# A decoder layer on eight cores: another order of the loads and of all calls

## The diff under test

The scratch `growth` of the position tables lies in the context's buffer `vctx` instead of the output buffer `oT`; so the first context load waits for the tables, and the first product with v (`times_v`) no longer does. The loads are issued in another order, and so are the calls of GpSimd, ScalarE, TensorE and VectorE. The calls themselves and their arithmetic are the same. Of the call lists the diff shows all of SyncE's, and of the others the beginning or the end; lines left out are marked.

```diff
-        growth = oT
...
         vctx = sb("vctx", [P, TT, KT, P])
+        growth = vctx
...
                 after(sp, ev_ready, TT * s)
+                sp.wait_ge(tab_pool, 3)
                 sp.dma_start(vctx[:], ctxT[s]).then_inc(ctx_ld[s], 16)
...
             load_x(0)
+            load_x(1)
             load_params()
-            load_x(1)
             load_constants()
+            load_weight("r")
+            load_positions()
+            load_weight("k")
+            load_weight("v")
+            load_x(2)
             load_lnb()
-            load_weight("r")
+            load_weight("g")
+            load_x(3)
             load_lnw()
+            load_wo()
             load_lora()
-            load_positions()
-            load_x(3)
-            load_weight("k")
-            load_x(2)
-            load_weight("v")
-            load_weight("g")
+            load_ctx(PREFIX)
+            load_ctx(MAIN)
+            load_ffn_bias()
             load_base()
-            load_ctx(PREFIX)
-            load_wo()
-            load_ffn_bias()
-            load_ctx(MAIN)
             load_up()
...
             position_tables()
             decayed_queries(0)
+            add_ln_bias(0)
+            decayed_queries(1)
+            decayed_keys(0)
+            product(0, 0)
+            product(0, 1)
+            product(0, 2)
             inverse_root(0, 2)
-            decayed_queries(1)
+            add_ln_bias(1)
             inverse_root(0, 3)
...
             tables()
-            scan_tables()
             evacuate("r", 0, 0)
             evacuate("r", 0, 1)
+            scan_tables()
             queries(0)
...
             add_wkv(3)
+            transpose_mid(2)
             lora_down(3)
-            ffn_base(3)
-            transpose_mid(2)
             keep_warm(2)
             ffn_lora(2)
+            ffn_base(3)
             transpose_mid(3)
...
-                    dve.wait_ge(tab_pool, 3)
                     after(dve, y_full, n - 1)
...
             parameter_tables()
+            decay_rate()
             shift_difference(0)
             shift_difference(1)
             mix("r", 0)
-            decay_rate()
             mix("k", 0)
+            mix("v", 0)
             row_stats(0, 2)
             row_stats(0, 3)
             moments(0, 2)
             add_eps(0, 2)
+            keys_to_tokens(0)
+            moments(0, 3)
+            mix("g", 0)
+            values_to_tokens(0)
             normalise(0, 2)
-            mix("v", 0)
-            moments(0, 3)
             add_eps(0, 3)
-            mix("g", 0)
+            times_v(0, 0)
...
```

More of the change, by code:

```diff
@@ L477, in _ @@
             decayed_queries(0)
+            add_ln_bias(0)
[4 more added lines that the diff above has]
+            product(0, 2)
             inverse_root(0, 2)
-            decayed_queries(1)
+            add_ln_bias(1)
             inverse_root(0, 3)
[L481 to L487, removed]
+            add(0, 1)
             product(0, 3)
@@ L490, in _ @@
             product(0, 4)
-            add(0, 1)
-            add_ln_bias(3)
+            decayed_keys(1)
+            product(1, 0)
             shift_difference(2)
-            product(1, 0)
             shift_difference(3)
@@ L497, in _ @@
             product(1, 2)
-            product(1, 3)
+            add_ln_bias(3)
             add(0, 2)
@@ L501, in _ @@
             add(0, 4)
+            product(1, 3)
             product(1, 4)
+            ones_matrix()
             add(1, 1)
-            add(1, 2)
[L505 to L512, removed]
+            product(2, 0)
+            decayed_keys(2)
+            product(2, 1)
+            product(2, 2)
+            inverse_root(1, 0)
+            decayed_queries(2)
+            add(1, 2)
             decayed_keys(3)
             inverse_root(2, 0)
+            product(2, 3)
+            add(1, 3)
             product(2, 4)
@@ L517, in _ @@
             add(2, 1)
+            product(3, 0)
+            product(3, 1)
+            product(3, 2)
+            decayed_queries(3)
             add(2, 2)
-            ones_matrix()
-            product(3, 0)
+            inverse_root(1, 1)
+            add(2, 3)
+            add(2, 4)
+            inverse_root(2, 1)
             later_terms(0)
[L522 to L526, removed]
             product(3, 3)
-            inverse_root(2, 1)
-            add(2, 4)
             add(3, 1)
@@ L545, in _ @@
             later_terms(3)
-            inverse_root(3, 2)
             own_term(3)
             numerator(3)
+            add_ffn_bias(2)
+            inverse_root(3, 2)
             inverse_root(3, 3)
-            add_ffn_bias(2)
             add_ffn_bias(3)
@@ L744, in _ @@
             scale_k(0, 1)
+            scale_k(0, 2)
             evacuate("v", 0, 0)
-            scale_k(0, 2)
+            scale_k(0, 3)
+            evacuate("v", 0, 1)
             keys(0)
-            evacuate("v", 0, 1)
-            scale_k(0, 3)
+            values(0)
             scale_k(0, 4)
-            values(0)
             evacuate("g", 0, 0)
             evacuate("g", 0, 1)
+            scale_k(1, 0)
             evacuate_xnT(2)
-            scale_k(1, 0)
             fetch_states(0, 0)
@@ L758, in _ @@
             fetch_states(0, 1)
-            keys(1)
             fetch_states(0, 2)
-            fetch_states(0, 3)
             scale_k(1, 1)
@@ L764, in _ @@
             scale_k(1, 2)
+            fetch_states(0, 3)
+            keys(1)
+            evacuate("r", 1, 1)
             scale_k(1, 3)
@@ L767, in _ @@
             scale_k(1, 4)
-            evacuate("r", 1, 1)
-            decay_table()
-            queries(1)
             fetch_states(1, 0)
+            fetch_states(1, 1)
             evacuate("k", 1, 0)
-            fetch_states(1, 1)
             evacuate("k", 1, 1)
             scale_k(2, 0)
+            queries(1)
+            fetch_states(1, 2)
             scale_k(2, 1)
             scale_k(2, 2)
-            fetch_states(1, 2)
             fetch_states(1, 3)
             scale_k(2, 3)
+            scale_k(2, 4)
+            keys(2)
             evacuate("v", 1, 0)
-            keys(2)
             evacuate("v", 1, 1)
-            scale_k(2, 4)
             values(2)
@@ L788, in _ @@
             fetch_states(2, 1)
-            later_exp(0)
             scale_k(3, 0)
@@ L793, in _ @@
             fetch_states(2, 3)
-            keys(3)
             scale_k(3, 2)
             scale_k(3, 3)
+            keys(3)
             values(3)
+            later_exp(0)
             queries(3)
             fetch_states(3, 0)
+            fetch_states(3, 1)
             scale_k(3, 4)
-            fetch_states(3, 1)
+            evacuate("g", 1, 0)
+            later_exp(1)
             fetch_states(3, 2)
-            later_exp(1)
             fetch_states(3, 3)
-            evacuate("g", 1, 0)
             evacuate("g", 1, 1)
@@ L808, in _ @@
             normalise(2, 2)
+            decay_table()
             later_exp(2)
@@ L813, in _ @@
             normalise(2, 3)
-            fetch_colsum()
             own_logs(3)
@@ L817, in _ @@
             own_exp(3)
+            fetch_colsum()
+            fetch_x2(2)
             router_exp(2)
-            fetch_x2(2)
+            fetch_x2(3)
+            evacuate_midT(2)
             router_exp(3)
-            evacuate_midT(2)
-            fetch_x2(3)
             evacuate_midT(3)
@@ L1022, in _ @@
             head_sums(0, 0)
+            head_sums(0, 1)
             project("g", 0, 0, 1)
             project("g", 0, 1, 0)
-            head_sums(0, 1)
             head_sums(0, 2)
@@ L1028, in _ @@
             transpose_xn(2)
+            head_sums(0, 3)
+            transpose_xn(3)
             chunk_states(0, 0)
+            head_sums(0, 4)
             chunk_states(0, 1)
-            transpose_xn(3)
-            head_sums(0, 3)
+            head_sums(1, 0)
             chunk_states(0, 2)
             chunk_states(0, 3)
-            head_sums(0, 4)
-            head_sums(1, 0)
             project("r", 1, 0, 0)
@@ L1041, in _ @@
             read_states(0, 0)
+            read_states(0, 1)
             head_sums(1, 1)
             head_sums(1, 2)
-            read_states(0, 1)
             read_states(0, 2)
+            read_states(0, 3)
             project("k", 1, 0, 0)
             project("k", 1, 0, 1)
-            read_states(0, 3)
-            project("k", 1, 1, 0)
             chunk_states(1, 0)
             chunk_states(1, 1)
+            project("k", 1, 1, 0)
             project("k", 1, 1, 1)
-            output_projection(0)
             head_sums(1, 3)
-            head_sums(1, 4)
             chunk_states(1, 2)
             chunk_states(1, 3)
+            head_sums(1, 4)
+            output_projection(0)
             project("v", 1, 0, 0)
@@ L1062, in _ @@
             head_sums(2, 0)
+            head_sums(2, 1)
             read_states(1, 0)
             read_states(1, 1)
-            head_sums(2, 1)
+            head_sums(2, 2)
```

(104 more changed lines are left out.)

## The program it belongs to

```python
# 1. RWKV attention: token shift, four projections, a scan per head (16 heads of 32)
xx = concat([x[:, 1:2], x[:, :-1]]) - x
r, k, v, g = ((x + xx * tm_n) @ W_n.T for n in "rkvg"); g = sigmoid(g)
w = exp(-exp(time_decay))
def step(S, (r_t, k_t, v_t)):
    kv = k_t[..., :, None] * v_t[..., None, :]
    o = einsum('bhi,bhij->bhj', r_t, S + u * kv)
    return w * S + kv, o
x = x + layernorm((o * g) @ Wo.T) * ln_w + ln_b
# 2. a WKV scan over time, keys from layernorm(x), values from the context
y = (A * p + E * v) / (A * q + E)              # p, q: decayed running sums
x = x + y
# 3. a feed-forward with a base matrix and a router that picks 2 of 8 LoRA experts
h = layernorm(x)
x = x + h @ base_w.T + base_b + 2.0 * lora_of_top2(h)
```

## The kernel as it stood

| what | value |
|---|---|
| time, median of 3 runs | 175.9 us |
| the profiled execution: its time, its span | 175.58 us, 173.6 us |
| TensorE busy (PE) | 159.6 us (92%) |
| VectorE busy (DVE) | 126.9 us (73%) |
| ScalarE busy (ACT) | 100.6 us (58%) |
| GpSimd busy (POOL) | 102.4 us (59%) |
| chain that ended last | PE 59%, DVE 13%, DMA 8%, ACT 7%, issue 5%, SyncE's queue 4% |
| bytes by DMA | 10.95 MB |

### Its profile

One profiled execution on the slowest core, in us unless ns is written; L12 is line 12 of the kernel. 1 busy time (PEld: TensorE's weight loads), 2 busy tenths in 40 slices (PEclk: granted clock), 3 DMA queues, 4 the chain that ended last, 5 costly groups with the idle time before them and its releaser, 6 DMA issues.

```text
span 173.6 us, 2627 instructions; the slowest of 8 cores (170.0 to 173.6 us)
## 1 busy us (share of the span) xinstructions
PE 159.6 (92%) x808; PEld 125.0 (72%) x808; DVE 126.9 (73%) x244; ACT 100.6 (58%) x240; POOL 102.4 (59%) x111
## 2 busy tenths in 40 slices
PE   7299689999999999999999999989999998999691
PEld 7298468887588879967888877868873655795450
DVE  2365035415238929987999989899999999999873
ACT  3037415699986997674989999988210244501020
POOL 8200894399971499639929569963982456333420
PEclk9969969999999999999999999999999999999998
DMA  6686993000000039210000000000230000000003
GB/s 89 222 218 207 315 320 151 4 2 2 0 0 4 2 100 389 119 51 9 0 2 0 0 4 0 2 0 0 59 126 0 0 4 0 0 0 2 0 0 121
DMA packets 3612, 10.95 MB, mean 63 GB/s; under 512 B 656, under 2 KB 1296, under 8 KB 2832
## 3 DMA queue, kind: packets, MB, share of 16 engines
q1 hardware_dynamic: 3600, 10.80, 19.6%
HBM read 10.28 MB, written 0.52 MB: 62 GB/s over the span
## 4 chain that ended last, share of the span: by engine, by line
PE 59%; DVE 13%; DMA 8%; ACT 7%; issue 5%; SPq 4%; POOL 1%; DVEq 1%; POOLq 0%
PE pj L864 21%; DMA w_k<-wkT 8%; PE st L889 8%; PE bk L914 8%; PE st L903 8%; PE hs L876 7%; DVE xnT L1349 4%; ACT kd L636 3%; ACT vexp L659 2%; PE pj L993 2%; ACT bdk L644 1%; DVE w_k L1339 1%; SPq L267 1%; SPq L293 1%; DVE x_sb L1300 1%
## 5 line engine op out<-in xcount | busy, mean ns | idle before, releaser
L439 POOL TENSOR_TENSOR prod<-rT,kd 128x512 f32<-128x512 f32 (+6 forms) x28 | 22.9, 830 | 11.3 <-ACT kd L636 4.4
L636 ACT ACTIVATE kd<-kT,wpow 128x16 f32<-128x16 f32 (+5 forms) x96 | 24.0, 331 | 2.8 <-POOL prod L439 2.7
L448 POOL TENSOR_TENSOR oT<-oT,muls 128x448 f32<-128x448 f32 (+6 forms) x28 | 22.6, 807 | 4.0 <-DVE muls L1257 2.2
L1266 DVE TENSOR_TENSOR_SCAN states<-wscan,states 128x544 f32<-128x544 f32 x16 | 22.8, 1456 | 0.5 <-ACT states L673 0.5
L373 POOL TENSOR_TENSOR rstd<-var,mhalf 128x1 f32<-128x1 f32 x14 | 7.9, 562 | 19.6 <-DVE var L1178 19.6
L903 PEld LDWEIGHTS st<-states,bdr 128*128 128x128 f32 x128 | 17.2, 191 | 2.2 <-issue 1.9
L864 PE MATMUL pj<-mix_sb,w_k 128*128 128x256 f32 x64 | 16.1, 409 | 2.3 <-DMA w_k<-wkT 2.3
L876 PE MATMUL hs<-prod,cc 128*128 128x512 f32 (+1 forms) x40 | 17.9, 550 | 0.0
L903 PE MATMUL st<-states,bdr 128*128 128x128 f32 x128 | 17.6, 289 | 0.0
L659 ACT ACTIVATE vexp<-vtok,cc 128x512 f32<-128x512 f32 x16 | 16.8, 1208 | 0.6 <-DVE vtok L1238 0.6
L1210 DVE SCALAR_TENSOR_TENSOR mix_sb<-xx,par,xnT 128x256 f32<-128x256 f32 x32 | 14.5, 513 | 3.6 <-PE pj L864 2.9
(11 more groups left out here) (139 smaller groups left out, 304.0 us busy)
## 6 DMA issues: line engine op xcount, KB each, us to landing
x_sb<-x SPq DMA_DIRECT2D x4, 256.0 KB, 8.4
w_r<-wrT SPq DMA_DIRECT2D x1, 1024.0 KB, 9.1
w_k<-wkT SPq DMA_DIRECT2D x1, 1024.0 KB, 14.7
w_v<-wvT SPq DMA_DIRECT2D x1, 1024.0 KB, 17.3
w_g<-wgT SPq DMA_DIRECT2D x1, 1024.0 KB, 18.5
w_r<-baseT SPq DMA_DIRECT2D x1, 1024.0 KB, 6.3
vctx<-ctxT SPq DMA_DIRECT2D x2, 512.0 KB, 5.3
w_o<-woT SPq DMA_DIRECT2D x1, 1024.0 KB, 9.2
```

What stands on the lines that cost most here:

```text
L439: ins = tt(tile(prod[:, k % RING, a:z], L - d), chunks(rT[:, at(n)])[:, :, d:L], src, ALU.mult)
L448: tt(o[:, :, d:L], o[:, :, d:L], tile(muls[:, mul_ring(n, j) % RING, a:z], L - d), ALU.add).then_inc(added, 1)
L636: ins = fn(tile(kd[:, k % 2, a + c * w:a + c * w + w], L - d), tile(kT[:, at(n), c, :], L)[:, :, 0:L - d], ACT.Copy, scale=by)
L1266: dve.tensor_tensor_scan(rows, wscan[:, c, :], rows, 0.0, ALU.mult, ALU.add).then_inc(s_ready, 1)
```

## Forecast, written ahead of the run

The prediction took the prologue to be bound by TensorE waiting for its second weight. Gains of 2.34, 1.56 and 0.7 us, with middle and tail at zero, summed to 4.6 us: 171.3 us, range 168.6 to 174.6.

## Timing with the edit

Slower: a run takes 4.2% more time than it did.

The changed kernel took 182.23 us, the median of 4 runs (181.58 to 183.64), against 175.44 us for the kernel before, measured beside it: a ratio of 1.0416 with a 95% interval of 1.0323 to 1.0509. It is slower by about 4%. The profiled execution took 182.05 us; the spans of its eight cores go from 175.2 to 179.7 us, before from 170.0 to 173.6.

The account below looks back on a forecast made before the run.

Parts of the forecast that it names:

- The step that failed first: Position tables, made from 18.0 us before, come earlier; their reader only feeds engines beside TensorE, so no time was counted.
- The step that passed over: In the prologue, the second token tile and w_r, with 256 KB less ahead, come sooner: 0.7 us gained.
- The gain that I counted on: In the prologue, w_k lands near 17 us; the key projection loses 2.34 us of idle and 1.56 us of slow clock.
- my estimate 17: In the prologue, w_k's load, with 2,079 KB ahead at about 192 KB/us, lands near 17 us.
- the sum: Prologue gains together: 2.34 us of idle, 1.56 us of slow clock and 0.7 us of earlier start, 4.6 us.
- The new orders in the middle I put at zero: In the middle, the new orders change the time by zero, since the matmul work is the same.
- the tail: At the end, zero change: the last tile's base product only changes places with the LoRA of the tile before.
- The rival that I named: In the tail, a second context load delayed over 5 us stalls sum_base through the base weight: about 178 us; slower 0.06.

## Review

### Why the prediction was wrong

I forecast 171.3 us, 4.6 us faster; the kernel took 182.2 us, about 6.8 us slower than the kernel before.

**The main cause** is that VectorE's mixes and GpSimd's position tables now run at the same time and take turns, one instruction each, on TensorE's path. Eight mixes that take 3.3 us took 8.5 (a single one up to 2.56 us, the median being 478 ns), and the receptance projection fell into three pieces and ended at 27.6 us instead of 20.0. With the tables held back until the second mix, and nothing else changed, the kernel took 176.18 us, 0.9998 (0.9969 to 1.0026) of the kernel before: the whole measured loss. That it came out even is partly luck: the shorter start makes up for a loss of 2.3 and 0.5 us further on, which is told below. The Trainium skill, "SBUF — State Buffer", section "Who interferes with whom", says that a VectorE instruction with two SBUF inputs contends with a GpSimd instruction that reads SBUF, and calls the port pair that the two engines share an exclusive lock. The trace agrees: the mixes read two SBUF tiles, and three of them and three table instructions fill 6.6 us by turns. The same section says that DMA doesn't contend with a compute engine; the trace agrees here too, as the mixes took 3.26 us beside loads of 320 GB/s once GpSimd was idle.

**The step that failed first**: "Position tables [...] come earlier too, but their reader only feeds engines beside TensorE". I looked at who reads the tables, and not at who works while they are made. Before, the tables ran from 18.0 us, when the mixes for r and k (12.3 to 15.6 us) were over. After the change, their constants had landed by 12.26 us, and the mixes began at 12.44.

**The step that I passed over**: the start was taken to come 0.7 us sooner. But moving the warm-up's zeros behind the first tile's statistics started the warm-up at 4.52 instead of 1.05 us, and TensorE, which works in order, did its transposes only at 8.95 (before 8.48, although their data now came sooner). So the mixes came no sooner than before, and fell into the time of the tables. With the zeros first again and all else as changed, the transposes came at 6.25 us, the mixes at 9.35, and the kernel took 174.31 us; nine of the 13 executions were at 0.9913 (0.9874 to 0.9953) of the kernel before, and in the one profiled, which took 178.08 us, the v projection started at a mean of 24.9 us on seven cores of eight (before 28.6) and at 29.23 on the eighth, where a late tile of x put the mixes beside the tables again.

**The gain that I counted on was there**, if smaller than given on the mean of the cores: the load of w_k landed at 3.53 + 12.0 = 15.5 us (my estimate 17), and with the tables held back the key projection followed the receptance projection without a gap, at a granted clock of 1.00 where the slowest core before had lost both 2.34 us of idle and 1.56 us of clock. Start to v became 2.1 us shorter with the tables held back (mean of eight cores) and 3.7 with the zeros first (the seven cores), against 4.6 in the sum. The sum was read on the slowest core; three of the eight cores before had no such wait.

**"The new orders in the middle I put at zero" failed by 2.3 us**, the same on all cores, and the tail by 0.5: TensorE now waits for ScalarE's state copies (1.21 us) and VectorE's products with v (0.39), and its idle time there grew by 1.4 us in all; the other 0.9 and the tail's 0.5 stay open. The same matmul work was no reason for the same time, since TensorE also needs its suppliers in time. The new calls with the old loads took 178.92 us (ratio 1.0147, 1.0082 to 1.0212), which bears this out. Moving one g projection of TensorE back to its old side of the state matmuls left the stretch at 48.8 us and only moved the wait; the call that causes it isn't found.

**The rival that I named did not come**: the base weight, loaded behind the second context, landed at 128.98 + 7.7 = 136.7 us and was there when its first product began, at 146.07, without a wait.

### What to carry to other kernels

Before a load is moved forward, look at what it releases and on which engine that work runs: a GpSimd stage that becomes ready early can take its turns out of VectorE's time just where TensorE waits for VectorE. In a list that is worked in order, a call that "costs nothing" (zeros for a warm-up) is on the path if what it feeds stands ahead of the first real work. And an order of loads and an order of calls belong together: the new loads with the old calls took 179.41 us (1.0154 of the kernel before), with a wait of 5.69 us on TensorE that neither full version has.

### What the runs showed of the hardware

- The turns are one instruction each, and the price of meeting GpSimd went by the length of its instructions: beside table instructions of 1.89, 2.07 and 2.40 us, mixes of 0.48 us took 1.99, 2.11 and 2.56; beside shorter GpSimd instructions of 1.35 and 1.45 us (with the zeros first) they took 1.47 and 1.49. The tables grew little, from 1.90, 1.89 and 2.35 before. Here the short instruction lost.
- The wait for the turn is inside an instruction's recorded length: VectorE shows as busy for 6.56 of 6.60 us with three mixes done and a fourth begun. Here the sign of waiting was the grown mean length of the 32 mixes (787 ns, before 513).
- On the core with the longest span the waits cost TensorE 5.1 us of idle, and behind the first two of them its granted clock was at the lower of its two levels (0.50, 1.2 GHz, from 17.00 to 23.70 us): the last 28 matmuls took 8.62 us, at 0.73 on the mean. Waits alone do not settle this: core 4 idled 0.84, 1.24 and 1.33 us before the three pieces, stayed at 1.00 and took 5.88 us for the last 26, while core 6, after 0.85, 1.24 and 1.28 us, fell to 0.50.
